# Giving the last full step of a software pipeline its own order on four engines

**Trace summary.** The page is one execution under the profiler, slowest core; times in us unless marked ns, Lnnn a source line. Parts: engine busy times, 40 slices in busy tenths (PEclk is TensorE's granted clock), DMA queues, the critical chain, the costliest instruction groups (busy, mean ns, idle before and its releaser), DMA issues.

```text
span 5223.1 us, 44785 instructions
## 1 busy us (share of the span) xinstructions
PE 2956.7 (57%) x10631; PEld 1828.6 (35%) x10631; DVE 2209.7 (42%) x13273; ACT 1981.4 (38%) x5053; POOL 2619.4 (50%) x2772
## 2 busy tenths in 40 slices
PE   4244545656564645656464646556574646556468
PEld 2022323334342423334342424334342424334245
DVE  4334344444434443444444443444443443444433
ACT  1223333433433433433433434333433434333344
POOL 4565554454545454454545455454545455454440
PEclk7566766767676776767677767778677776777668
DMA  2232222232323222232223222232223232222220
GB/s 90 77 88 76 75 73 72 64 84 66 82 69 84 69 79 71 66 84 66 74 69 86 62 80 76 72 80 66 75 70 86 64 81 77 70 80 64 72 65 5
DMA packets 155445, 380.08 MB, mean 73 GB/s; under 512 B 50602, under 2 KB 66860, under 8 KB 154924
## 3 DMA queue, kind: packets, MB, share of 16 engines
q0 software_dynamic: 135168, 358.12, 25.1%
q1 hardware_dynamic: 20012, 19.10, 1.2%
HBM read 368.62 MB, written 2.79 MB: 71 GB/s over the span
## 4 chain that ended last, share of the span: by engine, by line
PE 32%; issue 24%; another core or an unknown queue 21%; DVE 11%; ACT 11%; POOL 1%; DMA 0%; DVEq 0%; SPq 0%; ACTq 0%; POOLq 0%
PE bank_u L533 6%; PE bank_x L675 5%; PE bank_x L679 4%; PE bank_s L524 3%; DVE ring L1214 3%; ACT ring L860 3%; ACT ht L921 2%; PE bank_l L609 2%; PE bank_l L636 2%; PE bank_l L617 2%; PE bank_l L605 1%; PE bank_l L571 1%; ACT L854 1%; PE bank_s L525 1%
## 5 line engine op out<-in xcount | busy, mean ns | idle before, releaser
L456 POOL DMA_INDIRECT ring<-in_table_dram,idx x2752 | 2617.0, 951 | 2446.3 <-issue 883.7
L533 PE MATMUL bank_u<-ring,ident 128*128 128x512 f32 (+1 forms) x1376 | 781.1, 714 | 255.9 <-ACT ring L860 134.9
L860 ACT ACTIVATE ring<-ring,vu 128x128 f32<-128x128 f32 (+1 forms) x2752 | 820.8, 389 | 154.3 <-DVE vu L1220 66.0
L675 PE MATMUL bank_x<-z3t,w_s 128*128 128x255 f32 (+1 forms) x1408 | 508.1, 502 | 570.9 <-ACT ht L921 338.9
L1214 DVE CUSTOM_DVE_ANT_0 ring<-ring,bank_q 128x128 f32<-128x128 f32 (+1 forms) x2752 | 619.3, 282 | 463.6 <-issue 392.0
L921 ACT ACTIVATE ht<-bank_x,b_s 128x255 f32<-128x255 f32 (+1 forms) x704 | 289.6, 463 | 980.5 <-remote 445.6
L675 PEld LDWEIGHTS bank_x<-z3t,w_s 128*128 128x128 f32 x1408 | 332.6, 252 | 711.7 <-ACT ht L921 362.8
L533 PEld LDWEIGHTS bank_u<-ring,ident 128*128 128x128 f32 (+1 forms) x1376 | 313.9, 234 | 621.5 <-issue 466.7
L679 PE MATMUL bank_x<-ht,w_s 128*128 128x255 f32 (+1 forms) x1408 | 379.7, 413 | 96.1 <-issue 59.1
L1214 DVE DVE_READ_ACCUMULATOR2_ANT xu<- 128x1 f32 (+1 forms) x2752 | 224.3, 82 | 349.0 <-issue 348.7
L679 PEld LDWEIGHTS bank_x<-ht,w_s 128*128 128x128 f32 x1408 | 293.7, 214 | 161.4 <-issue 70.2
(11 more groups left out here) (197 smaller groups left out, 4016.1 us busy)
## 6 DMA issues: line engine op xcount, KB each, us to landing
ring<-in_table_dram,idx POOLq DMA_INDIRECT x2752
w_s<-in_w_dram SPq DMA_DIRECT2D x2, 2048.0 KB
x_s<-in_xg_dram SPq DMA_DIRECT2D x21, 191.2 KB
out_dram<-acc SPq DMA_DIRECT2D x21, 127.5 KB
h1p<-h SPq DMA_DIRECT2D x43, 42.5 KB
h<-h2p SPq DMA_DIRECT2D x43, 42.5 KB
ring<-in_pq_w_dram SPq DMA_DIRECT2D x1, 512.0 KB, 3.5
ring<-in_pkeys_dram SPq DMA_DIRECT2D x1, 512.0 KB, 4.1
```

The lines of the kernel that those rows point to most:

```text
L456: pool.indirect_dma_start(ring[0:rows, u, k, :], None, table, bass.IndirectOffsetOnAxis(ap=idx[0:rows, j, c:c + 1], axis=0)).then_inc(gath ...
L533: ins = mm(U[0:rows, :], ident[0:rows, 0:rows], ring[0:rows, u, 4 * c:4 * c + 4, D:ROW], start=(u == 0 and c == 0), stop=(u == UNITS - 1 a ...
L675: ins = mm(X[i % 2][:, m * n:m * n + n], w1_s[:, e, k * D:(k + 1) * D], x, start=True, stop=True)
L860: ins = act.activation(up, up, ACT.Copy, scale=vu[0:rows, u, k:k + 1])
```

**Timings so far.**

- median of 3 runs: 5218.69 us
- profiled execution: 5225.06 us, span 5223.1 us
- TensorE matmul busy: 2956.7 us (57%)
- VectorE busy: 2209.7 us (42%)
- ScalarE busy: 1981.4 us (38%)
- GpSimd busy (gathers): 2619.4 us (50%)
- mean granted TensorE clock: 0.715

**Computes.**

```python
h = tok(x, weight, bias)                 # 3 frames spliced, x @ W.T + b
h = h + attn0(layernorm(h))              # mean(XWv) + X @ (theta^T XWv) / (n sqrt d)
h = h + ffn0(layernorm(h))
#   8 heads: top 8 of 128 sub-scores in each half, top 8 of the 64 pair sums,
#   softmax over those; 64 rows of w_down and 64 of w_up are gathered per token,
#   vals = gelu(q . w_down) * softmax;  out = sum(vals * w_up)
h = h + attn1(layernorm(h))
#   8 heads of 64: q = softmax(x Wq), k = exp(x Wk), v = x Wv, causal linear
#   attention, divided by clip(sum of k . q, 1e-3);  @ Wo + bo
h = h + moe(layernorm(h))
#   pooled by a softmax over tokens, gates, top 2 of 8 experts per batch,
#   expert: gelu(gelu(x w1 + b1) w2 + b2), 128 -> 512 -> 128, weighted by the gates
```

**Change tried.** Steps 0 to 20 stay as they are. Step 21 gets a function of its own (`last_step`) on the DMA queue, TensorE, ScalarE and VectorE. In it group 20's attention begins after the first unit of tile 41, and all four units of tile 42 follow its routing. Experts 1 to 7 of group 20, which were in step 22, stand between the sums of tile 42. Step 22 is then only the attention of group 21, and step 23 its experts. The GpSimd program is not changed.

```diff
--- before.py
+++ after.py
@@ -314,7 +314,7 @@
 
                 assert self.n == self.per, (self.s, self.n, self.per)
 
-        def run_steps(eng, step):
+        def run_steps(eng, step, last_step):
 
 
             def nb(g):
@@ -324,8 +324,9 @@
                 step(s, nb(s + 1), nb(s), nb(s - 1), nb(s - 2))
             for s in range(3, GROUPS):
                 step(s, NB, NB, NB, NB)
-            for s in range(GROUPS, GROUPS + 3):
-                step(s, nb(s + 1), nb(s), nb(s - 1), nb(s - 2))
+            last_step(GROUPS)
+            step(GROUPS + 1, 0, 0, NB, 0)
+            step(GROUPS + 2, 0, 0, 0, NB)
 
         block = ctx.enter_context(nc.Block())
 
@@ -407,12 +408,21 @@
                     pack(s + 1, nxt)
                 if moe:
                     store(s - 2, moe)
+                if s == GROUPS + 1:
+                    store(s - 2, NB)
                 if cur == NB:
                     sp.wait_ge(l_h3, s)
                     sp.sem_inc(carried)
                     unpack(s, 0, cur)
 
-            run_steps(sp, step)
+            def last_step(s):
+                unpack(s - 1, 1, NB)
+                store(s - 2, NB)
+                sp.wait_ge(l_h3, s)
+                sp.sem_inc(carried)
+                unpack(s, 0, NB)
+
+            run_steps(sp, step, last_step)
             sp.wait_ge(stored, (GROUPS + 1) * 16)
 
 
@@ -800,7 +810,49 @@
                 if cur:
                     unit_sum(t0 + 1, 3, rows)
 
-            run_steps(pe, step)
+            def last_step(s):
+
+                a, b = s * 2 - 1, s * 2
+                spread_gates(s - 2, NB)
+                t_turn(b, 128)
+                t_scores(b, 128)
+                experts(s - 2, NB, 1, 3)
+                unit_sum(a, 0, 128)
+                l_turn(s - 1, NB)
+                l_queries(s - 1, NB, (0, 1))
+                experts(s - 2, NB, 3, 4)
+                l_queries(s - 1, NB, (2,))
+                l_keys(s - 1, NB, 0)
+                l_keys(s - 1, NB, 1)
+                l_values(s - 1, NB)
+                l_queries_turn(s - 1, NB)
+                experts(s - 2, NB, 4, 5)
+                unit_sum(a, 1, 128)
+                l_scores(s - 1, NB, 0)
+                experts(s - 2, NB, 5, 6)
+                l_weighted(s - 1, 0)
+                l_scores(s - 1, NB, 1)
+                experts(s - 2, NB, 6, 7)
+                l_weighted(s - 1, 1)
+                l_scores(s - 1, NB, 2)
+                experts(s - 2, NB, 7, E)
+                unit_sum(a, 2, 128)
+                l_weighted(s - 1, 2)
+                l_out(s - 1, NB)
+                unit_sum(a, 3, 128)
+                l_turn_out(s - 1, NB)
+                route(s - 1, NB)
+                experts(s - 1, NB, 0, 1)
+                unit_sum(b, 0, 128)
+                spread_gates(s - 1, NB)
+                experts(s - 1, NB, 1, 3)
+                unit_sum(b, 1, 128)
+                experts(s - 1, NB, 3, 5)
+                unit_sum(b, 2, 128)
+                experts(s - 1, NB, 5, E)
+                unit_sum(b, 3, 128)
+
+            run_steps(pe, step, last_step)
 
 
         @block.scalar
@@ -1032,7 +1084,51 @@
                     gate_soft(s - 1, att)
                     experts(s - 1, att, 0, 1)
 
-            run_steps(act, step)
+            def last_step(s):
+
+                a, b = s * 2 - 1, s * 2
+                unit_gelu(a, 0, 128)
+                unit_scale(a, 0, 128)
+                spread_gates(s - 2, NB)
+                t_turn(b, 1, 128)
+                t_scores(b, 128)
+                t_keep(b, 1, 128)
+                experts(s - 2, NB, 1, 3)
+                unit_gelu(a, 1, 128)
+                unit_scale(a, 1, 128)
+                l_turn(s - 1, NB)
+                experts(s - 2, NB, 3, 4)
+                l_keys(s - 1, NB, 0)
+                l_queries(s - 1, NB)
+                l_keys(s - 1, NB, 1)
+                t_soft(b, 128)
+                l_values(s - 1, NB)
+                experts(s - 2, NB, 4, 5)
+                unit_gelu(a, 2, 128)
+                unit_scale(a, 2, 128)
+                experts(s - 2, NB, 5, E)
+                l_out(s - 1, NB)
+                unit_gelu(a, 3, 128)
+                unit_scale(a, 3, 128)
+                l_turn_out(s - 1, NB)
+                l_residual(s - 1, NB)
+                pool_soft(s - 1, NB)
+                gate_soft(s - 1, NB)
+                experts(s - 1, NB, 0, 1)
+                unit_gelu(b, 0, 128)
+                unit_scale(b, 0, 128)
+                spread_gates(s - 1, NB)
+                experts(s - 1, NB, 1, 3)
+                unit_gelu(b, 1, 128)
+                unit_scale(b, 1, 128)
+                experts(s - 1, NB, 3, 5)
+                unit_gelu(b, 2, 128)
+                unit_scale(b, 2, 128)
+                experts(s - 1, NB, 5, E)
+                unit_gelu(b, 3, 128)
+                unit_scale(b, 3, 128)
+
+            run_steps(act, step, last_step)
 
 
         A_SHORT, L_SHORT = 14, 39
@@ -1498,7 +1594,61 @@
                 if att:
                     pool_rows(s - 1, att, lc)
 
-            run_steps(dve, step)
+            def last_step(s):
+
+                a, b = s * 2 - 1, s * 2
+                unit_dots(a, 0, 0, 128)
+                gates(s - 2, NB)
+                unit_share(a, 0, 0, 128)
+                end_tile(a - 1, s - 1, 1, 128)
+                tc = t_normalise(b, s, 1, 128)
+                experts(s - 2, NB, 0, 2)
+                sets = [l_rows(s - 1, NB)]
+                normalise(sets)
+                lc = sets[0][0]
+                unit_dots(a, 0, 1, 128, b)
+                t_best(b, 128, tc, 0, 2)
+                unit_share(a, 0, 1, 128)
+                l_queries(s - 1, NB, lc, (0, 1))
+                experts(s - 2, NB, 2, 3)
+                t_best(b, 128, tc, 2, 4)
+                l_queries(s - 1, NB, lc, (2,))
+                t_pairs(b, 128, tc)
+                t_decode(b, 1, 128, tc)
+                unit_dots(a, 0, 2, 128)
+                t_share(b, 1, 128, tc)
+                l_bounds(s - 1, NB, lc)
+                l_mask(s - 1, 0)
+                unit_share(a, 0, 2, 128)
+                experts(s - 2, NB, 3, 5)
+                l_divide(s - 1, 0, lc)
+                l_mask(s - 1, 1)
+                l_divide(s - 1, 1, lc)
+                l_mask(s - 1, 2)
+                experts(s - 2, NB, 5, 7)
+                l_divide(s - 1, 2, lc)
+                unit_dots(a, 0, 3, 128)
+                experts(s - 2, NB, 7, E)
+                unit_share(a, 0, 3, 128)
+                l_add(s - 1, NB, lc)
+                pool_scores(s - 1, NB, lc)
+                pool_rows(s - 1, NB, lc)
+                unit_dots(b, 1, 0, 128)
+                gates(s - 1, NB)
+                unit_share(b, 1, 0, 128)
+                end_tile(a, s, 0, 128)
+                experts(s - 1, NB, 0, 2)
+                unit_dots(b, 1, 1, 128)
+                unit_share(b, 1, 1, 128)
+                experts(s - 1, NB, 2, 4)
+                unit_dots(b, 1, 2, 128)
+                unit_share(b, 1, 2, 128)
+                experts(s - 1, NB, 4, 6)
+                unit_dots(b, 1, 3, 128)
+                unit_share(b, 1, 3, 128)
+                experts(s - 1, NB, 6, E)
+
+            run_steps(dve, step, last_step)
 
 
 # ---- launch: one core; the host lays the arrays out as the program reads them ----
```

**After the run.** The kernel now needs 1.7% more time.

The changed kernel takes 5313.54 us (median of 8 runs, 5292.59 to 5322.77), the kernel before 5223.43 us over 8 runs. The ratio is 1.0168, with a 95% interval of 1.0149 to 1.0187: about 90 us slower. The profiled execution spans 5329.2 us (5223.1 before).

A forecast was written before the change was run, and what follows sets the result against it. In the last step no engine was full; TensorE, VectorE and ScalarE wait in turn, VectorE crawling beside gathers. Last sum 61 us later, less 12 us in the tail, gave 49 us more: about 5265 us, range 5228 to 5298 us.

The forecast's parts named there:

- the end of routing: In the last step, routing of the group was put at about 5095 us, against 5106 us before.
- the first unit behind it: After routing in the last step, the second tile's first unit, with gates, was to take about 18 us.
- the three rounds of experts and unit: After the first unit, three serial rounds of experts, scaling, sum and smaller work: 19, 19 and 23 us.
- the gain in the tail: After the last sum, taking seven experts out of the last attention shrinks the tail by 12 us, to 98 us.
- the sum at 3.6 us: Within each round after routing, the unit's sum was put at 3.6 us.
- slower pace: In the last step's attention, a chain step beside gathers was to take 1.4 us.
- the quick pace: In the last step, a chain step with GpSimd quiet was to take about 0.2 us.

**Why the prediction was wrong in size and right in direction.**

The forecast was slower, 49 us in the last step, 5265 us in all with a range of 5228 to 5298 us. Measured was 5313.54 us, 90 us slower, outside the range. Of that, 78 us are in the last step by the traces. The path was the forecast one; what failed are the sizes of four of its terms: the end of routing (forecast 11 us earlier, measured 3), the first unit behind it (18 and 24.5 us), the three rounds of experts and unit (61 and 68.3 us) and the gain in the tail (12 and 5 us).

**The main cause** is that the units of the second tile now stand behind routing with experts between them, so that TensorE and ScalarE take turns instead of working side by side. From routing to the last sum passed 7.0 us before the change and 92.7 us after it. With the experts put back into the last attention, and everything else as changed, it was 35.1 us and the whole kernel 1.0040 times the time before instead of 1.0168: experts worth 27 us (7 at 3.84) cost 58 us in that place. In the last attention they cost 6 us, so that 55 of the 74 us between the traces go by putting them back. With the experts merely moved behind the four sums, as one block outside the attention, 33.5 of the 74 us went and the kernel was at 1.0060; with the experts left in place and ScalarE scaling one unit ahead, 16 us went. A round of the changed kernel, two experts and one unit, on ScalarE (the columns are start, duration, instruction and the idle time before it):

```profile
5164.00 0.84 ACT L973 ACTIVATE ht<-bank_x,b_s 128x255 f32<-128x255 f32 x2 [0.39 <-PE bank_x L685]
5164.86 1.28 ACT L906 ACT_TABLE_LOAD   x1
5166.15 0.22 ACT L906 ACTIVATE th<-xu 128x16 f32<-128x16 f32 x1
5166.61 4.78 ACT L912 ACTIVATE ring<-ring,vu 128x128 f32<-128x128 f32 x16 [0.24 <-DVE vu L1316]
5171.41 1.28 ACT L973 ACT_TABLE_LOAD   x1
5177.84 0.84 ACT L973 ACTIVATE ht<-bank_x,b_s 128x255 f32<-128x255 f32 x2 [5.15 <-PE bank_x L685]
...
5184.28 0.84 ACT L973 ACTIVATE ht<-bank_x,b_s 128x255 f32<-128x255 f32 x2 [0.39 <-PE bank_x L685]
```

From 5164.00 to 5184.28 us is one round, 20.3 us. TensorE waits 7.48 us (the idle time before its sum) while ScalarE ends an activation, loads a table, takes the gelu and scales, and then ScalarE waits 5.15 us while TensorE sums and runs a hidden layer.

**Right in kind, too small: the rounds.** That this turn-taking would be the largest cost was forecast, as three rounds in series of 19, 19 and 23 us; measured were 20.8, 20.4 and 27.1 us, 7.3 us more together. The term that failed in it is the sum at 3.6 us: after 7.1 to 7.5 us without work TensorE takes 5.5 to 5.8 us for it, at a granted clock of 0.67 in the first of them. With ScalarE one unit ahead, where TensorE doesn't wait for the scaling, the same sums took 3.60 us at 1.00. In the last round ScalarE also waits 2.15 us for the last output layer.

**Mis-sized: the first unit after routing.** It was put at 18 us; it took 24.5 us. VectorE's dot products for it met the gathers of the tile's last unit: the last five of 16 were issued between 5135.00 and 5142.01 us instead of within 1 us. The sum itself took 5.82 us instead of 3.6, which is 2.2 of the 6.5 us.

**Mis-sized: the end of routing.** It was put 11 us earlier than before (5095 against 5106 us). It came 6.3 us earlier counted from the sum of the first tile's first unit, and 2.8 us earlier counted from the last sum of the step before, though that count takes in a stretch that was anything from 42.5 to 71.6 us in the eight traces. By it, routing came 8.2 us later than forecast. The forecast took the attention beside gathers to go at a slower pace, 1.4 us an instruction instead of 0.2; what the trace shows are single waits of 28 and 13 us. Its row for the quick pace was also misread: the instruction at 4971.15 us in the kernel before runs beside gathers that had begun at 4965.25 us. The attention does start 18 us sooner, and gets next to no benefit from it. Two changes to the changed kernel show what holds it up. With the second tile's indices found first, routing came 25 us sooner (118.5 us after that sum instead of 143.9) and the whole kernel was at 1.0083. With the second tile's gathers held back until the attention was through, it came after 95.4 us: 48 us of the stretch go with the gathers beside it. Holding them gained nothing in all (1.0131, and 341.0 against 341.3 us by the traces), since the same waits then fall on the units.

**Mis-sized: the gain in the tail.** The prediction had the stretch after the last sum fall by 12 us; it fell by 5.0 us, from 109.8 to 104.8 us. The experts that had stood between the parts of the last attention had mostly filled waits, and had kept TensorE busy: it was busy for 90.7 us of that stretch with them and 75.8 us without, and the granted clock fell from 0.90 to 0.72, between the two levels of 1.2 and 2.4 GHz (0.5 and 1). How much of the missing 7 us is the clock, no run separates. In the old order with the experts as one block ahead of the attention, the stretch was 122.8 us, 13 us longer than interleaved. So taking them out of the attention is worth 5 us, and only doing them elsewhere for less than that could have paid.

The four terms together, 8.2 + 6.5 + 7.3 + 7.0 us, make the 29 us between the 49 forecast and the 78 measured. (The 49 us on top of the 5218.69 us known then give 5268 us, and not 5265.) The 12 us left of the 90 lie in steps that the change does not touch, and no term of the forecast stood for them; executions of the same steps differ by as much. With the 78 us alone the time would be near 5301 us, 3 us above the range: the range was too narrow above, since every term leant the same way.

By the Trainium skill, page "TensorE: Matmul & The Clock Gate", Part 1, the throttled clock is the array's default and activity lifts it. The traces agree: the sums of the rounds, after 7.1 to 7.5 us of idle time, took 5.5 us or more, the first of them at a granted clock of 0.67; the same sums in the kernel with ScalarE one unit ahead, with TensorE busy before them, took 3.60 us at 1.00.

**What to carry to other kernels.**

Before a unit of work is put between parts of another, look at what both engines do in one round: if the first engine feeds the second in one chain and the second feeds the first in the other (ScalarE's scaling feeds the sums, TensorE's hidden layers feed ScalarE's gelu), interleaving the two chains in one order on both engines makes them wait in turn. One unit of lookahead on the feeding engine gave back 16 us here, keeping like units together 33 us, and putting the experts back where they filled waits 55 us. Work that fills the waits of a chain of dependences costs little where it stands (5 to 6 us for 27 us of experts) and does not become a gain by being moved. Count how many units have to follow the last shared point: pulling one chain forward pushed three sums behind it, which cost 28 us even without experts between them.

**What the hardware showed.**

A burst of gathers on GpSimd holds up the issue of the other engines, and not at once. In the changed kernel the gathers of two units run from 5016.78 to 5056.5 us. VectorE works at full speed in the first 3 us, and then (VectorE's timeline):

```profile
5019.71 0.23 DVE L1297 TENSOR_TENSOR smh<-es,den 128x64 f32<-128x64 f32 x1
5047.92 0.18 DVE L1346 TENSOR_SCALAR dn<-bank_l 85x24 f32<-85x24 f32 x1 [27.98 <-remote]
5048.02 0.50 DVE L1352 TENSOR_TENSOR sm<-bank_l,causal 85x340 f32<-85x340 f32 x1
5061.84 0.51 DVE L1352 TENSOR_TENSOR sm<-bank_l,causal 85x340 f32<-85x340 f32 x1 [13.33 <-remote]
```

The scores that these instructions read were written at about 5027 us. With the second tile's gathers held back until the attention was through, the first of these waits was 5.6 us, and no other in the masks was as long as 5 us. Through ScalarE this becomes a gap on TensorE, which was 5.1 us long with the gathers held back:

```profile
5069.45 2.07 PE L685 MATMUL bank_x<-z3t,w_s 128*128 128x255 f32 x4 [37.89 <-ACT ht L973]
```

This is more than the 1.4 us per instruction that the prediction took from the rows before. ScalarE is held too. In the kernel with gathers held back, they run from 5054.96 us on for 80 us. The first expert's two groups of hidden matmuls were over at 5075.35 us, and ScalarE took them beside the gathers:

```profile
5078.86 0.84 ACT L976 ACTIVATE ht<-bank_x,b_s 128x255 f32<-128x255 f32 x2 [5.08 <-remote]
5089.36 0.84 ACT L976 ACTIVATE ht<-bank_x,b_s 128x255 f32<-128x255 f32 x2 [9.66 <-remote]
```

The second start is 14 us late. By the Trainium skill, page "SBUF — State Buffer", section "Who interferes with whom", only VectorE and GpSimd share a port pair, and TensorE and ScalarE wait on no one for theirs. By that rule the delay of ScalarE is no matter of that pair, and the 14 us say that the hold reaches further. Where it comes from was not tried and stays open.
